# Three small products of a fused attention and expert kernel: operands summed ahead on GpSimd

## The diff under test

GpSimd first adds the blocks of the weights elementwise: `wq` (2 blocks), `wo` times `bo` (4 blocks, the multiplication by `bo` now also on GpSimd), the gained `wo` (4 blocks) and `rw` (2 blocks). TensorE then needs one product for each sum instead of 2, 4 and 4 + 2. VectorE no longer builds the operand `bow`. The factor NX of the bias row moves to its copy out of PSUM. The sums use the tiles `os_` and `zq`, which the query stage fills later. In the order of the steps, the query mean goes from step 1 to 2, the bias row from 2 to 3, the gains from 3 to 2, the centring of the query weights from 2 to 3 with its row sums, row means and split one step later each, and GpSimd forms the low half of the second batch of x before that of the query weights.

```diff
-        bow = sba("bow", [P, C, P])
...
+        s_presum = sem("s_presum")
...
-        PREP_BIAS = 2 + C
-        PREP_QUERIES = PREP_BIAS + KH
+        PREP_GAIN = 2 + C + KH
+        PREP_QUERIES = PREP_GAIN + KH
         PREP_MEAN = PREP_QUERIES + 1
-        PREP_GAIN = PREP_MEAN + C + KH
-        PREP_BOUT = PREP_GAIN + 1
+        PREP_BOUT = PREP_MEAN + 1
+        SUM_QUERY, SUM_SCALED, SUM_BIAS, SUM_OUTPUT = 1, 2, 4, 7
+        wq_summed = os_[:, 0, :]
+        wo_biased = zq[:].rearrange("q a n -> q (a n)")
+        wo_summed = os_[:, 1, :]
         PREP_DONE = PREP_BOUT + C + KH
...
                 pe.wait_ge(s_mid, 16 * len(middle))
-                for k in range(KH):
-                    mm = pe.matmul(mean_q[:, 0:INNER], ones, wq[:, k, :], start=(k == 0), stop=(k == KH - 1))
-                mm.then_inc(s_mean, 1)
+                pe.wait_ge(s_presum, SUM_QUERY)
+                pe.matmul(mean_q[:, 0:INNER], ones, wq_summed, start=True, stop=True).then_inc(s_mean, 1)
             def bias_row():
-                pe.wait_ge(s_prep, PREP_BIAS)
-                for c in range(C):
-                    mm = pe.matmul(bias_o[:, 0:H], bow[:, c, :], wo[:, c, :], start=(c == 0), stop=(c == C - 1))
-                mm.then_inc(s_mean, 1)
+                pe.wait_ge(s_presum, SUM_BIAS)
+                pe.matmul(bias_o[:, 0:H], ones, wo_biased[:, 0:H], start=True, stop=True).then_inc(s_mean, 1)
                 pe.matmul(CKV[:, :], blank[:, 0:P], blank[:, :], start=True, stop=True)
-            steps(NB, [(0, keys), (1, k_turn), (0, values), (1, k_times_v)], {1: query_mean, 2: bias_row})
+            steps(NB, [(0, keys), (1, k_turn), (0, values), (1, k_times_v)], {2: query_mean, 3: bias_row})
-                pe.wait_ge(s_prep, PREP_GAIN)
+                pe.wait_ge(s_presum, SUM_OUTPUT)
                 pe.wait_ge(s_kexp, NB)
-                for c in range(C):
-                    pe.matmul(mean_o[:, 0:H], ones, wo[:, c, :], start=(c == 0), stop=(c == C - 1))
-                for k in range(KH):
-                    mm = pe.matmul(mean_o[:, H:H + E], ones, rw[:, k, :], start=(k == 0), stop=(k == KH - 1))
-                mm.then_inc(s_mean, 1)
+                pe.matmul(mean_o[:, 0:H + E], ones, wo_summed[:, 0:H + E], start=True, stop=True).then_inc(s_mean, 1)
...
-            def bias_operands():
-                dve.wait_ge(s_mid, 16 * len(middle))
-                for c in range(C):
-                    dve.tensor_scalar(bow[:, c, :], ones, bo[:, c:c + 1], float(NX), ALU.mult, ALU.mult)\
-                       .then_inc(s_prep, 1)
-
             def centre_queries():
...
             def gain_output():
-                dve.wait_ge(s_mean, 2)
+                dve.wait_ge(s_mid, 16 * len(middle))
+                dve.wait_ge(s_presum, SUM_SCALED)
                 for c in range(C):
...
             def bias_output():
-                dve.tensor_copy(bout[:], bias_o[:, 0:H]).then_inc(s_prep, 1)
+                dve.wait_ge(s_mean, 2)
+                dve.tensor_scalar(bout[:], bias_o[:, 0:H], float(NX), None, ALU.mult).then_inc(s_prep, 1)
...
             steps(NB, [(0, k_max), (1, k_sum), (-1, ctx_split), (0, between), (1, kv_scale)],
-                  {1: bias_operands, 2: centre_queries, 3: lambda: (mean_rows(), gain_output()),
-                   4: bias_output, 7: lambda: x_stats(4)})
+                  {2: gain_output, 3: centre_queries, 4: lambda: (mean_rows(), bias_output()), 7: lambda: x_stats(4)})
...
             steps(NB, [(1, keT_copy), (0, k_exp), (0, v_copy)],
-                  {0: wv_high, 2: sum_query_rows, 3: lambda: (centre_query_rows(), x_high(0)),
-                   4: lambda: (wq_high(), x_high(1)),
-                   5: lambda: x_high(2), 6: lambda: x_high(3), 7: lambda: x_high(4), 8: lambda: x_high(5)})
+                  {0: wv_high, 3: lambda: (x_high(0), sum_query_rows()), 4: lambda: (x_high(1), centre_query_rows()),
+                   5: lambda: (wq_high(), x_high(2)), 6: lambda: x_high(3), 7: lambda: x_high(4), 8: lambda: x_high(5)})
...
             pool.wait_ge(s_mid, 16 * len(middle))
+            pool.tensor_tensor(wq_summed, wq[:, 0, :], wq[:, 1, :], ALU.add).then_inc(s_presum, 1)
+            pool.tensor_tensor(wo_biased.rearrange("q (c h) -> q c h", c=C), wo[:],
+                               bo[:].unsqueeze(2).to_broadcast([P, C, H]), ALU.mult).then_inc(s_presum, 1)
+            for half in (2 * H, H):
+                pool.wait_ge(s_presum, SUM_SCALED if half == 2 * H else SUM_SCALED + 1)
+                pool.tensor_tensor(wo_biased[:, 0:half], wo_biased[:, 0:half], wo_biased[:, half:2 * half], ALU.add)\
+                    .then_inc(s_presum, 1)
             for i in range(4):
             pool.tensor_copy(slotcol[:], slots[:, 0:P].unsqueeze(2).to_broadcast([P, P, NT])).then_inc(s_const, 1)
+
+            pool.wait_ge(s_prep, PREP_GAIN)
+            gained = wo[:].rearrange("q c h -> q (c h)")
+            pool.tensor_tensor(wo_summed, gained[:, 0:2 * H], gained[:, 2 * H:4 * H], ALU.add).then_inc(s_presum, 1)
+            pool.wait_ge(s_presum, SUM_BIAS + 1)
+            pool.tensor_tensor(wo_summed[:, 0:H], wo_summed[:, 0:H], wo_summed[:, H:2 * H], ALU.add).then_inc(s_presum, 1)
+            pool.wait_ge(s_presum, SUM_BIAS + 2)
+            pool.tensor_tensor(wo_summed[:, H:H + E], rw[:, 0, :], rw[:, 1, :], ALU.add).then_inc(s_presum, 1)
...
             x_low(0)
+            x_low(1)
             wq_low()
-            x_low(1)
             for b in range(2, 4):
```

## The computation

```python
# attention: queries from the normed x, keys and values from a context of 120 rows
q = layer_norm(layernorm(x) @ Wq, ln_q_g, ln_q_b)          # 8 x 256 rows, inner width 512
q = softmax(q, over each head of 64) * 8
k = softmax(context @ Wk, over the context rows)
ctx = k^T v                                                # one 64 x 64 matrix a head
out = layer_norm(q @ ctx, ln_out_g, ln_out_b) @ Wout       # 512 -> 256
x = x + out
# experts: route with router_w * norm_weight, 8 experts, 256 tokens each, added back to x
```

## Where the time went without the edit

| what | before |
|---|---|
| median of three runs | 294.43 us (293.79 to 294.56) |
| the profiled execution's own time | 293.29 us |
| its span | 291.5 us |
| PE busy | 250.6 us (86%) |
| DVE busy | 210.1 us (72%) |
| POOL busy | 185.3 us (64%) |
| ACT busy | 182.9 us (63%) |
| mean granted TensorE clock | 0.932 |
| chain that ended last | PE 49%, POOL 25%, DVE 14%, issue 5% |

### One profiled run, no edit

One profiled execution on the slowest core, in us unless ns is written; L12 is line 12 of the kernel. 1 busy time (PEld: TensorE's weight loads), 2 busy tenths in 40 slices (PEclk: granted clock), 3 DMA queues, 4 the chain that ended last, 5 costly groups with the idle time before them and its releaser, 6 DMA issues.

```text
span 291.5 us, 5722 instructions
## 1 busy us (share of the span) xinstructions
PE 250.6 (86%) x1902; PEld 226.9 (78%) x1904; DVE 210.1 (72%) x609; ACT 182.9 (63%) x463; POOL 185.3 (64%) x237
## 2 busy tenths in 40 slices
PE   7999998879999989989811138999999999999990
PEld 4689897667899979979700126899999999999980
DVE  0486996679899879789677777346878769696530
ACT  2746876354554754757567710686879799898640
POOL 5450542989889889986559937727385857556322
PEclk9999999999999999999955555999999999999998
DMA  7989200001711111112276662404476777813113
GB/s 220 323 311 378 89 2 0 0 2 39 287 56 55 38 54 57 36 54 75 93 246 223 199 235 52 68 1 56 163 183 208 184 266 177 252 41 38 19 20 36
DMA packets 19681, 35.26 MB, mean 121 GB/s; under 512 B 5442, under 2 KB 15042, under 8 KB 17476
## 3 DMA queue, kind: packets, MB, share of 16 engines
q1 hardware_dynamic: 16068, 30.63, 31.1%
q0 software_dynamic: 3584, 4.26, 9.2%
HBM read 28.53 MB, written 6.36 MB: 120 GB/s over the span
## 4 chain that ended last, share of the span: by engine, by line
PE 49%; POOL 25%; DVE 14%; issue 5%; ACT 2%; DMA 1%; SPq 1%; POOLq 1%; DVEq 0%
POOL zq L1385 7%; PE bank L727 5%; PE bank L729 5%; PE bank L728 5%; PE bank L710 4%; PE bank L712 4%; PE bank L711 4%; POOL xs L1400 4%; DVE hits L987 3%; POOL rq L1381 3%; PE bank L670 3%; POOL ro L1391 2%; POOL r L1409 2%; PE bank L482 2%; POOL nm L1411 2%
## 5 line engine op out<-in xcount | busy, mean ns | idle before, releaser
L1464 POOL DMA_INDIRECT out_dram<-ys,idx x16 | 28.5, 1781 | 37.1 <-DVE ys L1125 35.0
L1101 DVE TENSOR_TENSOR hm_lo<-hm,hm_hi 128x512 fp32r<-128x512 f32 x32 | 22.0, 691 | 23.6 <-ACT hm_hi L1317 22.0
L727 PE MATMUL bank<-w_lo,hm_hi 128*128 128x256 f32 x128 | 37.4, 292 | 0.5 <-DVE hm_lo L1101 0.5
L729 PE MATMUL bank<-w_hi,hm_lo 128*128 128x256 f32 x128 | 36.2, 283 | 0.0
L728 PE MATMUL bank<-w_hi,hm_hi 128*128 128x256 f32 x128 | 36.2, 283 | 0.0
L1219 ACT ACTIVATE qT<-bank 128x512 f32<-128x512 f32 x16 | 9.6, 597 | 31.7 <-PE bank L571 31.7
L710 PE MATMUL bank<-xeT_lo,w_hi 128*128 128x256 f32 x96 | 27.2, 284 | 0.0
L711 PE MATMUL bank<-xeT_hi,w_hi 128*128 128x256 f32 x96 | 27.2, 283 | 0.0
L712 PE MATMUL bank<-xeT_hi,w_lo 128*128 128x256 f32 x96 | 27.2, 283 | 0.0
L1442 POOL DMA_INDIRECT xe<-xn_rows,idx x16 | 18.8, 1178 | 10.7 <-DVE idx L1042 5.7
L727 PEld LDWEIGHTS bank<-w_lo,hm_hi 128*128 128x128 f32 x128 | 24.6, 193 | 0.9 <-DVE hm_lo L1101 0.9
(11 more groups left out here) (220 smaller groups left out, 868.4 us busy)
## 6 DMA issues: line engine op xcount, KB each, us to landing
w<-in_w1T_dram SPq DMA_DIRECT2D x4, 1024.0 KB, 4.9
w<-in_w2T_dram SPq DMA_DIRECT2D x4, 1024.0 KB, 5.8
w_odd<-in_w1T_dram SPq DMA_DIRECT2D x4, 1024.0 KB
w_odd<-in_w2T_dram SPq DMA_DIRECT2D x4, 1024.0 KB, 5.1
w<-in_xT_dram SPq DMA_DIRECT2D x4, 512.0 KB, 9.0
xs<-in_x_dram SPq DMA_DIRECT2D x4, 512.0 KB, 9.9
out_dram<-x SPq DMA_DIRECT2D x16, 128.0 KB, 1.7
xn_rows<-xn SPq DMA_DIRECT2D x16, 128.0 KB, 1.7
```

Source lines behind the costliest of these rows:

```text
L727: pe.matmul(Y[s][:, 0:H], hm_hi[:, f, col], w2_lo[:, p, f, :], start=(f == 0), stop=False)
L729: mm = pe.matmul(Y[s][:, 0:H], hm_lo[:, f, col], w2_hi[:, p, f, :], start=False, stop=(f == FC - 1))
L1101: dve.tensor_tensor(hm_lo[:, 2 * g:2 * g + 2, :], hm[:, 2 * g:2 * g + 2, :], hm_hi[:, 2 * g:2 * g + 2, :].bitcast(F32), ALU.subtract).then ...
L1464: pool.indirect_dma_start(out_rows, bass.IndirectOffsetOnAxis(ap=idx[:, e, s:s + 1].bitcast(U32), axis=0), ys[:, p, s, :], None, compute_o ...
```

## A guess before measuring

TensorE was taken to bound the kernel from 8.2 to about 46 us, with VectorE equally tight after 27.5 us. 2.16 - 0.5 - 0.3 gave about 1.4 us saved: 293.0 us, range 291.7 to 294.4 us.

## Measured

Run time stayed within half a per cent, up by 0.47%.

| what | before | after |
|---|---|---|
| median, 22 executions each | 293.33 us (292.51 to 294.61) | 295.10 us (293.12 to 297.37) |
| ratio | 1 | 1.0047, 95% interval 1.0029 to 1.0064 |
| the profiled execution's own time | 293.29 us | 294.17 us |
| its span | 291.5 us | 292.4 us |
| PE, DVE, POOL busy | 250.6, 210.1, 185.3 us | 247.6, 212.1, 192.6 us |

The account below looks back on a forecast made before the run.

Parts of the forecast that it names:

- The saving on TensorE: First stage, query mean and bias row: two instructions left in each, so 0.86 + 1.30 = 2.16 us leaves the path.
- a saving in this stage does reach the end: First stage into query stage: queries start when TensorE and VectorE are through, so the saving should arrive nearly whole.
- the price of the new order on ScalarE: Steps 4 and 5: ScalarE centres and splits query weights between copies that TensorE waits for; 0.5 us lost.
- The price of GpSimd's work: First stage: GpSimd's work disturbs VectorE, mostly where the bias operand's time is spare; 0.3 us lost.
- GpSimd's sums: GpSimd around the bias row: about seven 512-wide units, 8 to 9 us, fitting its idle 12.26 us in time.
- The forecast of the other side: First stage: sums hold up VectorE, gained sum, low halves and queries late; 295.6 us; slower by over 0.3%: 0.09.

## Afterwards

### Why the prediction was wrong

The prediction had 1.4 us saved, from 2.16 us off TensorE less 0.5 us for ScalarE and 0.3 us for VectorE; 1.4 us were lost.

**The saving on TensorE was right.** It was forecast that the query mean and the bias row would shrink by 0.86 and 1.30 us, 2.16 us together. They shrank from 1.72 and 1.73 us to 0.87 and 0.44 us, by 2.14 us. With the sums on GpSimd and the old order of the preparation the kernel took 0.9920 of the time before (0.9901 to 0.9939), 2.3 us less; its stage of keys and values was 1.70 us shorter. So a saving in this stage does reach the end, as was forecast.

**The step that failed is the price of the new order on ScalarE, 0.5 us.** The query weights are centred by VectorE, their rows summed by ScalarE, and the copy of a turned batch stands behind the row sums. One batch later, TensorE waited 1.62 us for that copy. The prediction looked at the steps where ScalarE centres and splits, where the changed kernel's profile shows no wait of TensorE, and not at the step where it sums; it did not follow the centring from VectorE through ScalarE to TensorE. With the new order alone put into the kernel before, the kernel took 1.0038 of its time (1.0011 to 1.0064), 1.1 us more. In the changed kernel the new order costs 1.0047 / 0.9920 = 1.013 against the old one, about 3.7 us. With only the centring and the row sums one step earlier again, the changed kernel took 1.0000 (0.9978 to 1.0023) of the time before, so these two steps alone account for about 1.4 us.

**The price of GpSimd's work, 0.3 us, was mis-sized for the same reason.** It was argued that the sums fall where VectorE has time to spare, since its operand of 2.58 us is gone. That room was smaller than it looked: where the operand ran ahead of GpSimd's wide cast it took 0.96 us, and the rest of the 2.58 was a stretch beside that cast, which the change keeps. In the old order the argument nearly holds even so: with the sums made beside the kernel before, and not used, it took 1.0020 (1.0000 to 1.0041) of its time, 0.6 us more. But the change also moved the gains one step forward, and the sums had pushed the wide cast back to just there. The four gains took 3.00 us, one of them 2.03 us while the cast of 1.89 us ran; with GpSimd's seven sums and products reduced to one column, which leaves the means and the bias row uncomputed, the gains took 1.14 us, the centring came 2.26 us earlier, TensorE's wait of 1.62 us was gone and the kernel took 0.9944 (0.9922 to 0.9966) of the time before. So in the new order the sums cost about 3.0 us. The Trainium skill (SBUF — State Buffer, "SBUF: two separate sides") says that some of VectorE's instructions, those with two inputs in SBUF among them, share a pair of ports with GpSimd under an exclusive lock, held for a whole instruction. That agrees with the rows: a 128x240 subtraction took 1.98 us beside GpSimd's multiplication of 1.95 us and 0.41 us without, and one gain grew by about the length of the cast.

**The main cause** is thus the new order of the preparation where it meets GpSimd's sums: the sums push a wide cast of GpSimd's back onto the gains, the gains delay the centring, the centring ScalarE's row sums, and these a copy that TensorE waits 1.62 us for, now that it arrives earlier. Beside the kernel before, the order alone costs 1.1 us and the sums alone 0.6 us; with the sums in place the order costs 3.7 us, which takes the 2.3 us saved and 1.4 us more. (Another 0.41 us of waiting of TensorE, for the low half of a context, comes from the sums themselves: VectorE's subtraction beside the wide multiplication.) That the cast is what stretches the gains is read from the traces; no kernel was run with the cast alone at another place, which might have kept the new order cheap.

**The forecast of the other side** had VectorE held up three or four times by a microsecond, the low halves and the queries late, and 295.6 us. Its number came near the measured 295.10 us, its path only in part. The stretches were there: of 1.98, 1.25 and 3.00 us. That the gained sum would come late and delay the queries was not; TensorE formed the output mean without waiting for it.

**GpSimd's sums** were estimated at 8 to 9 us. They took 1.31 + 1.95 + 2.14 and 1.29 + 0.73 + 0.20 us, 7.6 us: the wide multiplication took 1.95 us for 1024 columns, less than twice 1.25 us, and an addition of 256 columns took 0.73 us and not a whole unit.

**What stays open.** The profiles show the stage 2.28 us longer in the new order than in the old, both with the sums, and the ratios show 3.7 us; with and without the sums' work in the new order it is 1.75 us against 3.0 us. So 1.3 to 1.4 us of each difference is not placed in the stage. The changed kernel's 22 executions spread over 4.2 us, those with the old order, six, over 0.7 us. Two things were seen and not summed up. The clock falls to 0.50 in some profiles behind TensorE's gaps, at some 1.4 to 1.6 us each; filling all three gaps of the stage left the changed kernel at 1.0040 (1.0018 to 1.0062). And GpSimd's sums begin when the last of nine loads has landed and the low half of the value weights is done, at 13.4 to 15.1 us in the profiles, so which of VectorE's instructions they stretch differs from one execution to the next.

### What to carry to other kernels

Follow a moved preparation through every engine that it passes, to the copy or product queued behind it. Its price is set there, and it grows when the engine that waits has just been made faster. Work given to an idle GpSimd is not free for VectorE, and it also pushes back what GpSimd did before: look at what stands beside what after everything has moved. A long duration in a profile can be a stretch beside another engine and not work; removing the instruction then frees less than its duration. And try the parts of a change one by one: here the sums with the old order gave 0.8%, and the reordering that came with them took more than all of it.

### What the runs showed of the hardware

One long GpSimd instruction can hold up one VectorE instruction by about its own length: beside the cast of 1.89 us one of four equal 128x128 products took 1.96 us and the shortest 0.28 us, and one of four equal 128x256 gains 2.03 us and the shortest 0.34 us.

A TensorE gap of 1.9 us (0.8 and 0.8 us within 2.3 us in other profiles) can be followed by 3.3 us at a granted clock of 0.50, and need not be: the changed kernel's profile has both its 1.62 us gap and its two late ones at a clock of 1.00 throughout. The Trainium skill (TensorE: Matmul & The Clock Gate, "Part 1: The HAM clock gate") says that the number of slow matmuls at the start of a kernel varies between executions of one kernel. Each kernel here has one profile, so no run counts them; the mean granted clock of the changed kernel, 0.921 to 0.937 over its 22 executions, does vary.

The clock also came back around the start of the first expert, at 182.3 to 185.8 us in the nine profiles: from 0.8 us ahead of the expert's first product to 1.7 us behind it. In the six profiles where it came ahead, 5.84 to 5.87 us passed from that product to the products that find the next tokens; in the other three, the changed kernel's, the one with the old order and the one with all gaps filled, it was 6.37 to 6.62 us. In the pair of profiles before and after, that alone made 0.8 us of the span (5.84 and 6.62 us). It does not follow the order of the preparation, as the fastest kernel has it too. One pair of profiles is not enough to place a difference of 1 us; the stage's own length and the kernels with one part each were.
